# Two layers of a recommendation tower's top network, written as 64-column halves on TensorE

## The edit

In h1 and h2 each matmul with 128 weight columns becomes two matmuls with 64 weight columns each, one for PSUM partitions 0 to 63 and one for 64 to 127, with the same moving data of 128 columns. In h1 both halves of the first contraction tile come ahead of both halves of the second; in h2 the halves alternate within each contraction tile. Nothing else is changed.

```diff
+            def top_half(weights, t, half):
+
+                return weights[:, t * P + HID * half:t * P + HID * half + HID]
+
             def top_h1_mm(c):
                 pe.wait_ge(dense_in[c % 2], 16 * loads(c))
                 pe.wait_ge(top_read, TURN["h1", c])
                 for t in range(TOP1 // P):
-                    nc.tensor.matmul(top_ps[:, t, :], wt1[:, 0, t * P:(t + 1) * P], top_z[c % 2][:, 0, :],
-                                     start=True, stop=False)
-                    ins = nc.tensor.matmul(top_ps[:, t, :], wt1[0:REST + DIM, 1, t * P:(t + 1) * P],
-                                           top_z[c % 2][0:REST + DIM, 1, :], start=False, stop=True)
+                    for half in range(2):
+                        nc.tensor.matmul(top_ps[HID * half:HID * half + HID, t, :], top_half(wt1[:, 0, :], t, half),
+                                         top_z[c % 2][:, 0, :], start=True, stop=False)
+                    for half in range(2):
+                        ins = nc.tensor.matmul(top_ps[HID * half:HID * half + HID, t, :],
+                                               top_half(wt1[0:REST + DIM, 1, :], t, half),
+                                               top_z[c % 2][0:REST + DIM, 1, :], start=False, stop=True)
                 ins.then_inc(top_written, 1)
 
             def top_h2_mm(c):
                 pe.wait_ge(top_read, TURN["h2", c])
                 for u in range(TOP2 // P):
                     for t in range(TOP1 // P):
-                        ins = nc.tensor.matmul(top_ps[:, u, :], wt2[:, t, u * P:(u + 1) * P], top_h1[:, t, :],
-                                               start=(t == 0), stop=(t == TOP1 // P - 1))
+                        for half in range(2):
+                            ins = nc.tensor.matmul(top_ps[HID * half:HID * half + HID, u, :],
+                                                   top_half(wt2[:, t, :], u, half), top_h1[:, t, :],
+                                                   start=(t == 0), stop=(t == TOP1 // P - 1))
                 ins.then_inc(top_written, 1)
```

## The program it belongs to

```python
e = jnp.stack([tbl_0[ids[:, 0]], ..., tbl_31[ids[:, 31]]], axis=1)      # 2048 x 32 x 16
xk, outs = e, []
for W in (W0, W1, W2):                                                  # three layers of 64
    xk = relu(einsum('bmd,bhd,mhk->bkd', e, xk, W))
    outs.append(sum(xk, axis=2))
z = concatenate(outs, axis=1)                                           # 2048 x 192
h = concatenate([z, dense_ctx], axis=1)                                 # 2048 x 208
h = maximum(h @ W_top1 + b_top1, 0.0)                                   # 2048 x 512
h = maximum(h @ W_top2 + b_top2, 0.0)                                   # 2048 x 256
y = h @ W_top3                                                          # 2048 x 1
```

## Where the time went without the edit

| | before |
| --- | --- |
| median of 3 runs | 1199.86 us (1199.17 to 1200.56) |
| the profiled execution's own time | 1200.42 us |
| its span in the trace | 1198.6 us |
| PE busy | 1133.8 us (95%), 6344 instructions |
| DVE busy | 1090.1 us (91%) |
| POOL busy | 975.6 us (81%) |
| ACT busy | 271.8 us (23%) |
| chain that ended last | PE 74%, POOL 11%, DVE 7%, issue 6% |
| chain, share of PE L613 + L615 + L623 | 1% + 1% + 2% |
| granted clock of TensorE, mean | 0.996 |

### One profiled run, no edit

One profiled execution on the slowest core, in us unless ns is written; L12 is line 12 of the kernel. 1 busy time (PEld: TensorE's weight loads), 2 busy tenths in 40 slices (PEclk: granted clock), 3 DMA queues, 4 the chain that ended last, 5 costly groups with the idle time before them and its releaser, 6 DMA issues.

```text
span 1198.6 us, 16279 instructions
## 1 busy us (share of the span) xinstructions
PE 1133.8 (95%) x6344; PEld 536.0 (45%) x6344; DVE 1090.1 (91%) x551; ACT 271.8 (23%) x465; POOL 975.6 (81%) x691
## 2 busy tenths in 40 slices
PE   0389999999999999999999999999999999999998
PEld 0123336364553636455363645435354443535444
DVE  0489999999999999999999999999999999999992
ACT  0112122222222222222222222222222222222211
POOL 6778788888888888888888888888888888885450
PEclk9899999999999999999999999999999999999999
DMA  3887565677656567765666775566676656676130
GB/s 101 243 287 244 185 201 200 221 239 230 202 162 196 204 216 240 227 194 172 191 210 215 241 227 185 177 191 213 217 241 210 186 163 202 215 234 237 37 71 1
DMA packets 108077, 234.55 MB, mean 196 GB/s; under 512 B 20224, under 2 KB 37904, under 8 KB 108000
## 3 DMA queue, kind: packets, MB, share of 16 engines
q1 hardware_dynamic: 54720, 162.14, 37.5%
q10 hardware_dynamic: 36896, 67.13, 20.3%
q0 software_dynamic: 16384, 4.23, 3.5%
HBM read 157.92 MB, written 8.40 MB: 139 GB/s over the span
## 4 chain that ended last, share of the span: by engine, by line
PE 74%; POOL 11%; DVE 7%; issue 6%; DMA 1%; SPq 0%; ACT 0%; DVEq 0%; POOLq 0%; ACTq 0%
PE acc L541 65%; POOL emb L302 7%; DVE zv L375 6%; POOL zp L316 4%; PE top_ps L623 2%; PE top_ps L613 1%; PE acc L565 1%; PE top_ps L615 1%; PE top_ps L605 1%; DMA rot<-x_rows 1%; PE top_ps L630 1%; PE top_ps L592 1%; DMA x_rows<-x0t 0%; POOL x_sum L327 0%; SPq L240 0%
## 5 line engine op out<-in xcount | busy, mean ns | idle before, releaser
L375 DVE TENSOR_TENSOR zv<-x_ps,rot 128x2048 f32<-128x2048 f32 (+1 forms) x516 | 1073.1, 2146 | 60.8 <-PE acc L541 38.5
L541 PE MATMUL acc<-zv,w_sb 128*64 128x512 f32 x3356 | 774.5, 596 | 18.4 <-DVE zv L375 14.9
L302 POOL DMA_INDIRECT emb<-tables,idx x512 | 487.5, 952 | 142.8 <-issue 133.4
L541 PEld LDWEIGHTS acc<-zv,w_sb 128*64 128x64 f32 x3356 | 300.1, 137 | 394.9 <-issue 278.4
L316 POOL TENSOR_TENSOR zp<-rot,x_rep 128x1024 f32<-128x1024 f32 x125 | 429.1, 3433 | 33.5 <-PE acc L541 19.3
L425 ACT ACTIVATE x_ps<-x_rep 128x1024 f32<-128x1024 f32 x128 | 132.0, 1031 | 369.5 <-DVE zv L375 236.0
L541 PE MATMUL acc<-zp,w_sb 128*64 128x512 f32 x740 | 185.8, 593 | 1.4 <-POOL zp L316 1.0
L452 ACT ACTIVATE x_sb<-acc 128x256 f32<-128x256 f32 (+1 forms) x128 | 59.3, 489 | 343.0 <-PE acc L541 342.6
L541 PE MATMUL acc<-zv,w 128*64 128x256 f32 x1024 | 119.8, 387 | 13.4 <-DVE zv L375 13.4
L541 PEld LDWEIGHTS acc<-zp,w_sb 128*64 128x64 f32 x740 | 63.6, 137 | 98.5 <-issue 73.9
L541 PEld LDWEIGHTS acc<-zv,w 128*64 128x64 f32 x1024 | 71.3, 138 | 60.1 <-DVE zv L375 18.7
(11 more groups left out here) (30 smaller groups left out, 162.8 us busy)
## 6 DMA issues: line engine op xcount, KB each, us to landing
rot<-x_rows SPq DMA_DIRECT2D x256, 512.0 KB, 7.7
x_rep<-x_sb ACTq DMA_DIRECT2D x256, 256.0 KB
quad<-x_rows SPq DMA_DIRECT2D x32, 512.0 KB
emb<-tables,idx POOLq DMA_INDIRECT x512
x_rows<-x0t SPq DMA_DIRECT2D x128, 64.0 KB
w_sb<-w SPq DMA_DIRECT2D x2, 512.0 KB
wt<-w_top SPq DMA_DIRECT2D x1, 512.0 KB
wt<-w_top SPq DMA_DIRECT2D x1, 256.0 KB
```

The source lines that it names most:

```text
L302: nc.gpsimd.indirect_dma_start(emb[s % EMBS][:, i, :], None, tables, bass.IndirectOffsetOnAxis(ap=idx[:, s, i:i + 1], axis=0)).then_inc(ga ...
L375: nc.vector.tensor_tensor(out=zv[:, n % RING, 0:tiles, :], in0=bass.AP(x_ps[unit % 2], 0, [[STEP, P], [0, tiles], [1, STEP]]), in1=rot[s % ...
L541: ins = nc.tensor.matmul(acc[bank][HID * ab:HID * ab + HID, 0:width], weights, z[:, ab * BANK + n * width:ab * BANK + (n + 1) * width], st ...
```

## Forecast, written ahead of the run

It took TensorE as the limit mid-kernel, so 0.11 to 0.22 us saved per layer and block, over 16 blocks and 2 layers, gave 3.5 to 7 us; taking 4.8 us, it forecast 1195.0 us, between 1191.5 and 1199.

## Measured

Change in run time: -0.18%.

The changed kernel takes 1197.47 us (median of 17 runs, 1196.21 to 1199.21) against 1199.69 us for the kernel before, in runs on the same chip. The ratio is 0.9982, with a 95% interval of 0.9975 to 0.9988: 2.2 us, or 0.18%, faster. The profiled execution took 1197.23 us, with a span of 1195.4 us.

A forecast was written before the change was run, and what follows sets the result against it.

The forecast's parts named there:

- two halves of 64 columns run side by side: In h1 and h2, 32 half-width instructions stream like the fold of layers 0 and 1, taking 1.76 to 1.87 us.
- the lower end of what was expected: For each top layer's 32 instructions: 1.76 us at half of 0.11 us each, against 1.87 us at the fold's pace.
- The strongest way to the slower side: In h1 and h2, halves run singly: 32 take 3.5 us, kernel near 1248 us; slower by over 0.2% had 0.07.
- The price of 0.059 us per instruction: Fold of layers 0 and 1: 14 instructions take 0.82 us; at that pace a top layer's 32 take 1.87 us.
- the passage between column halves and the full array: At entry and exit of h1: about 0.20 us of its 1.98 us, half at each; h2 takes the same 1.98 us.
- The working: The prediction's arithmetic for h1: 16 x 0.11 = 1.78 us of streaming, out of 1.98 us.
- The size of the saving: In h1 and h2: 0.11 to 0.22 us per layer and block, 3.5 to 7 us over 16 blocks and 2 layers.
- the last term: In some stretches a wait for VectorE or GpSimd ends last, taking a little back; 4.8 us of 3.5 to 7 kept.
- The outcome held most likely: Whole kernel: faster by over 0.2%, chance 0.72; within 0.2% had 0.21, slower by over 0.2% had 0.07.

## Review

### Why the prediction was right in direction and where two of its terms were off

The main cause of the measured outcome: the 64-column halves make TensorE's own work 0.76 us shorter per block of 128 rows, but until its last gather at about 1072 us GpSimd's queue needs 70.75 us per block whatever TensorE does, and TensorE needed only 70.01 us already. With GpSimd's adds cut to a quarter the halves were worth 11.9 us (1196.87 to 1185.02 us); with GpSimd as it is they are worth 2.2 us (1199.69 to 1197.47 us). Halves in only the three blocks whose top layers come after GpSimd's last gather gave 2.1 us, in the thirteen others 0.1 us, within an interval of 1.1 us either way.

- That two halves of 64 columns run side by side, as in the fold of layers 0 and 1, held. h1's 32 instructions take 1.76 us, 0.055 us each, the lower end of what was expected. The strongest way to the slower side, each half at its own 0.109 us and 1248 us in all, did not come. The price of 0.059 us per instruction that the fold was given rests on 14 of its 16 instructions; from its first start (605.77 us) to its sixteenth (606.69 us) it is 0.061 us.
- That part of the old 1.98 us of each layer is not streaming but the passage between column halves and the full array fits all that was measured: h1 and h2 fell to 1.76 and 1.75 us, which is 16 x 0.11 us. (The working gave that product as 1.78 us, which belongs to 0.111 us per instruction; 0.20 to 0.22 us were left for the passage.) In block 15, where both layers stand alone behind a wait for ScalarE and have no product matmul beside them, the chain gives h2 2.07 us before and 1.99 us after: there is hardly anything to save where no product matmul stands beside the layer. The Trainium skill, "TensorEngine Tiling (Array Packing)", section "Key Properties", says that a change of tiling mode drains TensorE. The trace agrees: with neighbours of the same mode about 0.22 us per layer are gone. No run changed the mode alone, so that the drain is the reason is argued and not shown.
- The size of the saving, forecast as 0.11 to 0.22 us per layer and block, was too small. It was read between the first start of a layer and the start of what follows. What runs ahead of a full-width layer gets longer too: the eight product instructions before h1 took 1.97 us and now take 1.72 us, those before h2 took 1.82 and now take 1.72 us. (Where GpSimd sets the pace, in blocks 8 to 12 of the kernel before, the eight ahead of h1 take only 1.82 us too; why, no run here shows.) TensorE's own pace moved from 70.01 to 69.25 us per block, 0.38 us per layer and block, and over the kernel 11.9 us, not 3.5 to 7.
- The step that failed is the last term, that waits for VectorE or GpSimd would take "a little" back. GpSimd's pace took 9.7 us of 11.9. The argument rested on one stretch, 550 to 700 us, with TensorE busy 150.00 us, and on VectorE's spare 5 us; GpSimd's 131.79 us in that row was taken for slack. In that stretch the kernel before did run at TensorE's own 70.01 us, so that reading was right. From 700 us on, the same trace has h1 every 70.75 us, and GpSimd has no free time in either stretch: its gaps of 0.30 us between gathers are part of its queue. An added 1.38 us per block on GpSimd lengthened each block by 1.35 us.
- The forecast of 1195.0 us missed the measured 1197.47 us by 2.5 us. That the time lies in the range of 1191.5 to 1199 us is partly luck: two errors, a saving set too small and a loss set far too small, partly cancelled. The outcome held most likely, faster by over 0.2% with a chance of 0.72, did not come: 0.18% lies within 0.2%, which had 0.21.

The Trainium skill, "GPSIMD Engine Reference", section "When to use GPSIMD", states that a DMA issued through GpSimd has its descriptors generated by cores of that engine. The trace agrees in that each of the 512 gathers shows as work on GpSimd, 0.94 to 1.11 us long and 0.95 us on average; what fills the 0.30 us after it, no run here shows.

### What to carry to other kernels

Before pricing a saving on the busiest engine, write down every engine's time per repeated block from start to start, its gaps without a releaser included, and compare these paces: here 70.01 us for TensorE and 70.75 us for GpSimd, though their busy shares were 95% and 81%. Read the pace in several places of the kernel, since a head start of the slower engine lets the faster one run at its own pace for hundreds of microseconds until it catches up: here 5.42 us of lead lasted TensorE for seven blocks. And when matmuls of another array shape stand in the middle of a stream, count what they cost from the work ahead of them, not from their own first start.

### What the runs showed of the hardware that was not expected

- A group of full-width matmuls among column halves cost 0.38 us more than the same work in halves (69.25 for 70.01 us per block with two groups), and a good part of it stood ahead of the group: up to 0.25 us before h1, 0.10 us before h2.
- At equal work, 32 instructions of 64 weight columns in two halves stream as fast as 16 of 128 columns: 1.76 us against 16 x 0.11 = 1.76 us. Twice as many instructions and weight loads show no cost here.
- The paces repeat almost to the hundredth: 70.01 us thirteen times in a row with GpSimd relieved and full-width layers, 69.25 us with halves. Such a distance shows differences of 0.1% that single times, which spread over 3 to 4 us here, don't.
